# First attention of a four-layer kernel: channel projections as 64x64 quarters, the exponent ahead of the values' copy, key projection behind the transposes

## The diff under test

The block-diagonal weight w_diag becomes w_quad, which holds the 64x64 weight in all four quarters. Each channel projection becomes four 64x64 products of 256 columns: the result's partitions are then 2 halves of the positions x 64 channels, and its two banks are the two items. kpad and vpad hold one padded row of 256 positions per item, so their evacuations become three copies each: the main one and two halos that cross from one half's partitions to the other's. The q projection takes the upper 256 columns of both o_ps banks and k, v and output the lower ones. Item and half thus change roles: half h of a pass is now item h of the pair. On ScalarE exp stands ahead of keep_values in both halves, and out_evacuate waits for the next q projection. On TensorE the output and q projections stand between chunks of v_proj, project_k behind the last bank of transposes, turn_values(p, 1) behind two chunks of v_proj, and several waits move. The context tile ctx_t has one buffer in place of two.

```diff
 PITCH = 64
-PADDED = D - STRETCH + PITCH
+ITEM = D // 2
+PADDED = ITEM - STRETCH + PITCH
...
-        ctx_t = al.sb("ctx_t", [P, 2, D])
+        ctx_t = al.sb("ctx_t", [P, D])
...
         wvl = al.sb("wvl", [P, KT, GROUPS * DK], F32R)
-        w_diag = al.sb("w_diag", [P, 4, P])
+        w_quad = al.sb("w_quad", [P, 4, P])
...
         qx = al.sb("qx", [P, STRETCHES, QUAD, STRETCH])
-        kpad, vpad = al.sb("kpad", [P, PADDED]), al.sb("vpad", [P, PADDED])
+        kpad, vpad = al.sb("kpad", [P, 2, PADDED]), al.sb("vpad", [P, 2, PADDED])
...
         o_ps = al.ps("o_ps", [P, 2, D])
-        kv_ps = [al.ps("kv_ps0", [P, D]), al.ps("kv_ps1", [P, D])]
+        kv_two = al.ps("kv_ps", [P, 2, D])
+        kv_ps = [kv_two[:, 0], kv_two[:, 1]]
         eff_ps = [bank[:, 0:PAIRS * RANK] for bank in kv_ps]
-        q_ps, k_ps, v_ps = o_ps[:, 1], o_ps[:, 0], o_ps[:, 0]
+        v_ps, out_ps, q_ps = o_ps[:, :, 0:ITEM], o_ps[:, :, 0:ITEM], o_ps[:, :, ITEM:]
...
+        def k_ps(p):
+            return kv_two[:, :, 0:ITEM] if isinstance(p, int) and p == 0 else o_ps[:, :, 0:ITEM]
+        def quarters():
+            for r in range(2):
+                for c in range(2):
+                    yield slice(r * SEQ, r * SEQ + SEQ), slice(c * SEQ, c * SEQ + SEQ), r, c
+        def project(pe, banks, n, moving):
+            for rows, cols, r, c in quarters():
+                last = pe.matmul(banks[cols, r], w_quad[rows, n, cols], moving[rows, c * ITEM:c * ITEM + ITEM],
+                                 start=True, stop=True)
+            return last
+        def padded_parts(pads, banks):
+            low, high = slice(0, SEQ), slice(SEQ, P)
+            return ((pads[:, :, PAD:PAD + ITEM], banks, slice(0, P)),
+                    (pads[high, :, 0:PAD], banks[low, :, ITEM - PAD:], low),
+                    (pads[low, :, PAD + ITEM:ITEM + WIN - 1], banks[high, :, 0:WIN - 1 - PAD], high))
...
-                if not isinstance(p, int) or p >= 2:
-                    sp.wait_ge(s["l0v"], p - 1)
-                    sp.wait_ge(s["ctx_in"], 16 * p)
-                sp.dma_start(tile_of(ctx_t, p % 2), ctx_view[:, ds(p, 1), :].rearrange("p o d -> p (o d)"))\
+                after(sp, s["l0v"], p)
+                sp.dma_start(ctx_t[:], ctx_view[:, ds(p, 1), :].rearrange("p o d -> p (o d)"))\
...
                 sp.dma_start(wv_land(k), a["wv"][k * P:k * P + P, :]).then_inc(wv_in[k], 16)
-            sp.wait_ge(s["ctx_in"], 16)
+            load_wk(1)
             load_ctx(1)
-            load_wk(1)
...
                 for h in range(QUAD):
-                    last = act.activation(qx[:, :, h], q_ps.rearrange("p (i t) -> p i t", t=STRETCH), ACT.Identity,
+                    last = act.activation(qx[:, :, h].rearrange("p (b i) t -> p b i t", b=2),
+                                          q_ps.rearrange("p b (i t) -> p b i t", t=STRETCH), ACT.Identity,
...
                 after(act, s["vt"], 2 * p)
-                act.activation(vpad[:, PAD:PAD + D], v_ps, ACT.Identity, bias=bias[:, 2:3]).then_inc(s["v_ev"], 1)
-            def out_evacuate(p, bank):
+                for pads, values, rows in padded_parts(vpad, v_ps):
+                    last = act.activation(pads, values, ACT.Identity, bias=bias[rows, 2:3])
+                last.then_inc(s["v_ev"], 1)
+            def out_evacuate(p, banks):
...
                 after(act, s["x_add"], p)
-                act.activation(otmp[:], bank, ACT.Identity, bias=gbo[:], scale=gates[:, 0:1]).then_inc(s["o_ev"], 1)
+                act.activation(otmp[:].rearrange("p (b t) -> p b t", b=2), banks, ACT.Identity, bias=gbo[:], scale=gates[:, 0:1]).then_inc(s["o_ev"], 1)
...
                     after(act, s["v_st"], 16 * p)
-                act.activation(vrow[:, h], kv_ps[h][:], ACT.Copy).then_inc(s[f"v{h}_ev"], 1)
+                act.activation(vrow[:, h], kv_ps[h], ACT.Copy).then_inc(s[f"v{h}_ev"], 1)
...
                     keep_turned(p - 1, 1)
+                exp(p, 0)
                 keep_values(p, 0)
-                exp(p, 0)
...
                 if before:
-                    out_evacuate(p - 1, o_ps[:, 0])
+                    if more:
+                        act.wait_ge(s["l0q"], p + 2)
+                    out_evacuate(p - 1, out_ps)
...
                 keep_turned(p, 0)
+                exp(p, 1)
                 keep_values(p, 1)
-                exp(p, 1)
...
             ffn.keep_a(act, eff_ps[1], 3)
-            out_evacuate(PAIRS - 1, s_ps[:, 0])
+            out_evacuate(PAIRS - 1, s_ps[:, 0:2, 0:ITEM])
...
         def _(pool):
-            pool.memset(w_diag[:], 0.0).then_inc(s["zeroed"], 1)
...
             pool.wait_ge(s["small_in"], 16)
-            pool.wait_ge(s["zeroed"], 4)
-            for h in (0, 64):
-                pool.tensor_copy(w_diag[h:h + 64, :, h:h + 64], w4[h:h + 64].rearrange("c (n o) -> c n o", n=4))\
-                    .then_inc(s["diag"], 1)
+            for c in (0, SEQ):
+                pool.tensor_copy(w_quad[:, :, c:c + SEQ], w4.rearrange("c (n o) -> c n o", n=4)).then_inc(s["diag"], 1)
...
                 dve.tensor_tensor(krot[:, h].rearrange("p (b q) -> p b q", q=SEQ),
-                                  kv_ps[h][:].rearrange("p (b q) -> p b q", q=SEQ),
+                                  kv_ps[h].rearrange("p (b q) -> p b q", q=SEQ),
...
                 dve.wait_ge(s["l0k"], p + 1)
-                dve.tensor_scalar(kpad[:, PAD:PAD + D], k_ps, bias[:, 1:2], None, ALU.add).then_inc(s["k_ev"], 1)
+                for pads, keys, rows in padded_parts(kpad, k_ps(p)):
+                    last = dve.tensor_scalar(pads, keys, bias[rows, 1:2], None, ALU.add)
+                last.then_inc(s["k_ev"], 1)
...
             norm.apply(dve, xn[:], x_all[:, 0], 0)
-            dve.wait_ge(s["zeroed"], 3)
+            dve.wait_ge(s["zeroed"], 2)
...
             def k_proj(p, h, part=None):
-                return three_passes(pe, kv_ps[h][:], lambda k: (wh[:, k], wl[:, k]),
+                return three_passes(pe, kv_ps[h], lambda k: (wh[:, k], wl[:, k]),
...
             def v_proj(p, h, part=None):
-                return three_passes(pe, kv_ps[h][:], lambda k: (tokh[:, k], tokl[:, k]),
+                return three_passes(pe, kv_ps[h], lambda k: (tokh[:, k], tokl[:, k]),
...
             def project_q(p):
-                pe.wait_ge(norm.applied, p + 1)
-                pe.matmul(q_ps, w_diag[:, 0], xn[:], start=True, stop=True).then_inc(s["l0q"], 1)
+                project(pe, q_ps, 0, xn).then_inc(s["l0q"], 1)
             def project_k(p):
-                pe.wait_ge(s["ctx_in"], 16 * p + 16)
-                pe.matmul(k_ps, w_diag[:, 1], tile_of(ctx_t, p % 2), start=True, stop=True).then_inc(s["l0k"], 1)
+                project(pe, k_ps(p), 1, ctx_t).then_inc(s["l0k"], 1)
             def project_v(p):
-                pe.matmul(v_ps, w_diag[:, 2], tile_of(ctx_t, p % 2), start=True, stop=True).then_inc(s["l0v"], 1)
-            def project_out(p, bank):
-                pe.wait_ge(s["att"], 2 * p + 2)
-                for h in range(2):
-                    last = pe.matmul(bank[:, h * (D // 2):(h + 1) * (D // 2)], w_diag[:, 3],
-                                     att[:, h].rearrange("p e (n c) t -> p n e (c t)", c=2), start=True, stop=True)
+                project(pe, v_ps, 2, ctx_t).then_inc(s["l0v"], 1)
+            def project_out(p, banks):
+                for rows, cols, r, c in quarters():
+                    last = pe.matmul(banks[cols, r], w_quad[rows, 3, cols],
+                                     att[rows, c].rearrange("p e (n c) t -> p n e (c t)", c=2), start=True, stop=True)
...
                         last = pe.matmul(s_ps[:, g, slot * PITCH:slot * PITCH + SPAN], qx[r, n].rearrange("p h t -> p (h t)"),
-                                         kpad[r, n * STRETCH:n * STRETCH + SPAN], start=True, stop=True)
+                                         kpad[r, h, n % PER_HALF * STRETCH:n % PER_HALF * STRETCH + SPAN],
+                                         start=True, stop=True)
...
-            def turn(p, h):
+            def turn(p, h, banks=range(BANKS)):
                 if isinstance(p, int) and p == 0:
-                    pe.wait_ge(s["zeroed"], 4)
+                    pe.wait_ge(s["zeroed"], 3)
                 pe.wait_ge(s["norm"], 2 * p + h + 1)
-                for b in range(BANKS):
+                for b in banks:
...
                 for b in range(BANKS):
-                    n = (h * PER_HALF + first_of(b)) * STRETCH
-                    last = pe.transpose(o_ps[:, 1, b * P:b * P + P], vpad[:, n:n + P], ident[:])
+                    n = first_of(b) * STRETCH
+                    last = pe.transpose(o_ps[:, 1, b * P:b * P + P], vpad[:, h, n:n + P], ident[:])
...
-            def turned(p, h, more=True):
-                pe.wait_ge(s["vt_ev"], 2 * p + h + (2 if more else 1))
+            def turned(p, h):
+                pe.wait_ge(s["vt_ev"], 2 * p + h + 1)
...
                 after(pe, s["v0_ev"], p)
```

(39 more changed lines are left out.)

## The program it belongs to

```python
def _L0_xattn_ref(x, cond, Wq, bq, Wk, bk, Wv, bv, Wo, bo):   # HEADS 8, WINDOW 16
    q = _pointwise(Wq, bq, x)          # einsum('oc,bct->bot', W, t) + b
    k = _pointwise(Wk, bk, cond)
    v = _pointwise(Wv, bv, cond)
    k = jnp.pad(k, ((0, 0), (0, 0), (pad_left, pad_right)))   # 8 and 7
    v = jnp.pad(v, ((0, 0), (0, 0), (pad_left, pad_right)))
    idx = jnp.arange(T)[:, None] + jnp.arange(W)[None, :]
    k_win = k[:, :, idx].reshape(B, H, hd, T, W)
    v_win = v[:, :, idx].reshape(B, H, hd, T, W)
    dots = jnp.einsum('bhdt,bhdtw->bhtw', q.reshape(B, H, hd, T), k_win) * hd ** -0.5
    out = jnp.einsum('bhtw,bhdtw->bhdt', jax.nn.softmax(dots, axis=-1), v_win)
    return _pointwise(Wo, bo, out.reshape(B, C, T))

x = x + tanh(g_xattn[0]) * _L0_xattn_ref(_layernorm(x), ctx, ...)
x = x + tanh(g_ffn[0])   * _L0_ffn_ref(_layernorm(x), ...)
x = x + tanh(g_xattn[1]) * _L1_xattn_ref(_layernorm(x), ctx, ctx, mask, ...)
x = x + tanh(g_ffn[1])   * _L1_ffn_ref(_layernorm(x), ...)
```

## Where the time went without the edit

| | before |
|---|---|
| median of 3 | 824.42 us |
| the profiled execution's own time | 826.87 us |
| its span | 825.0 us |
| PE busy | 758.2 us (92%) |
| DVE busy | 568.9 us (69%) |
| ACT busy | 357.2 us (43%) |
| POOL busy | 319.5 us (39%) |

### Profiler output for the unedited kernel

How to read it: one execution, slowest core, us unless ns; L and a number is a source line. 1 busy time by engine, 2 the same in 40 slices (tenths; PEclk the granted TensorE clock), 3 DMA queues, 4 the chain that set the end, 5 groups by cost and what they waited for, 6 DMA issues and landing times. The chain is left out here.

```text
span 825.0 us, 16323 instructions
## 1 busy us (share of the span) xinstructions
PE 758.2 (92%) x6160; PEld 576.2 (70%) x6160; DVE 568.9 (69%) x920; ACT 357.2 (43%) x654; POOL 319.5 (39%) x246
## 2 busy tenths in 40 slices
PE   5899999999979898789999999899999999999995
PEld 2687777777855456567777777677787677677682
DVE  4798879888923765774774964955946947847766
ACT  6656675565624223352444243433433523523321
POOL 2754665456522312551451533424423423513110
PEclk8999999999989999899999999999999999999997
DMA  8432211221109010120310310310302201100002
GB/s 295 169 93 77 76 40 36 76 76 51 52 11 249 2 49 21 29 78 24 103 52 1 102 51 0 112 41 26 127 0 72 81 0 51 51 0 27 1 1 103
DMA packets 35411, 51.65 MB, mean 63 GB/s; under 512 B 5675, under 2 KB 17963, under 8 KB 35379
## 3 DMA queue, kind: packets, MB, share of 16 engines
q1 hardware_dynamic: 35235, 50.93, 19.2%
q10 hardware_dynamic: 144, 0.29, 0.1%
HBM read 40.73 MB, written 10.49 MB: 62 GB/s over the span
## 5 line engine op out<-in xcount | busy, mean ns | idle before, releaser
L1256 POOL TENSOR_TENSOR g_qsw<-g_qsw,att_sinq 128x512 f32<-128x512 f32 x64 | 82.3, 1291 | 212.0 <-ACT g_qsw L1163 212.0
L87 PE MATMUL att_a_ps<-att_xTh,att_wql 128*128 128x512 f32 x256 | 105.6, 413 | 14.3 <-DVE g_qcos L1305 10.0
L1163 ACT ACTIVATE g_qsw<-att_a_ps 64x512 f32<-64x512 f32 x128 | 75.8, 592 | 84.7 <-PE att_a_ps L87 66.8
L87 PE MATMUL att_a_ps<-att_xTh,att_wqh 128*128 128x512 f32 x256 | 101.0, 394 | 0.0
L87 PE MATMUL att_a_ps<-att_xTl,att_wqh 128*128 128x512 f32 x256 | 100.6, 393 | 0.0
L87 PE MATMUL att_a_ps<-g_woh,g_ol 128*128 128x512 f32 x224 | 89.7, 400 | 1.8 <-POOL g_wol L1262 1.8
L87 PE MATMUL att_a_ps<-g_woh,g_oh 128*128 128x512 f32 x224 | 89.2, 398 | 0.0
L87 PE MATMUL att_a_ps<-g_wol,g_oh 128*128 128x512 f32 x224 | 89.1, 398 | 0.0
L1305 DVE TENSOR_TENSOR g_qcos<-att_a_ps,att_cosq 128x512 f32<-128x512 f32 x64 | 44.1, 689 | 59.4 <-ACT g_qsw L1163 59.3
L1369 DVE SCALAR_TENSOR_TENSOR all_x_all<-att_a_ps,all_small,all_x_all 128x512 f32<-128x512 f32 x64 | 47.8, 747 | 49.2 <-PE att_a_ps L87 49.2
L1188 ACT ACTIVATE g_oh<-g_o_ps 128x512 fp32r<-128x512 f32 x56 | 30.4, 595 | 102.9 <-PE g_o_ps L1490 102.8
(11 more groups left out here) (187 smaller groups left out, 1642.1 us busy)
## 6 DMA issues: line engine op xcount, KB each, us to landing
att_wq_land<-in_wq SPq DMA_DIRECT2D x8, 1024.0 KB, 6.1
att_wo_land<-in_wo SPq DMA_DIRECT2D x8, 1024.0 KB, 5.3
k_scratch<-a_krot SPq DMA_DIRECT2D x8, 512.0 KB, 2.6
v_scratch<-a_vrow SPq DMA_DIRECT2D x8, 512.0 KB, 3.6
att_kT<-k_scratch SPq DMA_DIRECT2D x8, 512.0 KB, 3.8
att_vr<-v_scratch SPq DMA_DIRECT2D x8, 512.0 KB, 3.4
a_ctx_t<-in_ctx SPq DMA_DIRECT2D x8, 256.0 KB, 3.8
a_land<-in_wk SPq DMA_DIRECT2D x8, 256.0 KB, 4.0
```

The lines of the kernel that those rows point to most:

```text
L87: last = pe.matmul(out, w, m, start=(k == 0 and n == 0), stop=(k == k_steps - 1 and n == 2))
L1163: act.activation(qsw[h:h + 64, i % 2], bank("q", i, first)[64 - h:128 - h, :], ACT.Copy)\
L1256: pool.tensor_tensor(t, t, sinq[:].rearrange("p (o q) -> p o q", o=1).broadcast_to([P, D // SEQ, SEQ]), ALU.mult).then_inc(s["qsin"], 1)
```

## A guess before measuring

TensorE was taken to set the pace; 26.4 - 1.4 + 2.4 - 0.8 gave 26.6 us a pass, 26.2 with overlapping stalls. Eight passes save about 1.6 us, start and end about 1.5: 821.5 us, range 813 to 828.

## Timing with the edit

The edit cost 0.81% of the run time.

The changed kernel takes 832.7 us (median of 4, 829.57 to 835.65) against 824.19 us before: ratio 1.0081, 95% interval 1.0062 to 1.0101, so 0.8% slower (the two medians alone are 1.0% apart). The profiled execution took 829.57 us, its span 827.8 us. Single executions of either kernel lie about 3 us from their median. Part of that goes with the granted clock: the four executions of the changed kernel have a mean of 0.983 at 829.57 us and 0.977 at 835.65 us, and the two profiles differ in the later layers (0.93 before and 0.95 after between 300 and 400 us). So the stage is compared by its passes. In the profiles its last output copy starts at 242.13 us before and 248.72 after, 6.6 us later.

What follows compares the result with a forecast made beforehand.

Steps and rivals of the forecast that it cites:

- The waits had been forecast at 2.4 us: TensorE's expected stalls per pass: 1.0 and 0.5 us for the turned-values copies, 0.9 us for the queries' evacuation.
- TensorE sets the pace: In the stage's eight passes TensorE was taken as the limit, busy 25.81 of 26.40 us of a pass.
- Four projections save 1.4 us: On TensorE each projection, as four side-by-side quarters, drops from 0.86 to 0.5 us: 1.4 us a pass, 11.5 over eight.
- The halo copies cost 0.4 us: On ScalarE two small halo operations, an estimated 0.2 us each, come ahead of the copy of the turned values.
- The exponent ahead of the copy costs a stall of 1.0 and one of 0.5 us: TensorE waits before the last key and value chunks for ScalarE's turned-values copy, now behind a 1.50 us exponent.
- 0.9 us lost behind the queries' copies: Before the last transposes TensorE awaits 2.7 us of query evacuation after a 0.8 us output copy, with 2.7 us other work.
- The stalls overlap, so 26.2 instead of 26.6 us: Following the chain through both engines, part of the stalls overlap with each other, giving a pass of 26.2 us.
- The first count, 26.6: Plain sum per pass without overlap of stalls: 26.4 - 1.4 + 2.4 - 0.8 = 26.6 us.
- 0.5 us of gaps are absorbed by the stalls: TensorE's 0.5 us of issue gaps per pass vanish into the new stalls, counted with 0.3 us of a present wait.
- 1.5 us at the start and the end: Two projections at the lower clock before the first scores and the last output projection save together about 1.5 us.
- The other side: If ScalarE waits overlap with TensorE's work, the whole 11.5 us and the start remain: 812 us; faster by over 0.5%, 0.40.

## Looking back

### Why the prediction was wrong

The forecast was a small gain, 821.5 us in a range of 813 to 828, and the kernel became 0.8% slower, 832.7 against 824.2 us. A pass, of which the stage makes eight, went from 26.4 to 27.7 us, not to the 26.2 of the forecast. The outcome comes from longer waits of TensorE on ScalarE in each pass: TensorE's idle time per pass rose from 0.6 to 2.3 us while its busy time fell by only 0.4. The largest single part, and the main cause, is the pair of halo copies on the chain from the values' projection to the copy of the turned values. With the halo copies alone left out, the pass took 26.87 us, which is 0.86 of the 1.31 us that it had grown by, and the kernel 825.8 us against 825.4 for the kernel before. (A pass was still 0.45 us longer than before; the time is level because the end of the stage took 32.6 us in that profile and 36.6 before.) The second part is the wait for the queries' copies. Leaving out two of the four saves 0.89 us a pass in the changed kernel but also 0.64 in the kernel before.

By differences of starts the pass adds up as 26.4 - 1.2 (projections) + 2.5 (new waits: 1.35, 0.90 and 0.25) - 0.5 (waits of the kernel before) + 0.6 (interruptions of TensorE) = 27.8, measured 27.73. The waits had been forecast at 2.4 us, so their sum was right. The steps that failed are that parts of them would hide each other (0.4 us), that they would absorb 0.5 us of gaps, that TensorE's interruptions were put at nothing (0.6 us), and that the projections would save 1.4 us (1.2).

- **TensorE sets the pace: right before, wrong after.** The kernel before kept TensorE busy for 25.8 of 26.4 us. After the change the pass is a ring: the values' projection, ScalarE's padded copies, four transposed copies, the exponent and the values' copy, the last key chunk on TensorE, attend, scores, value chunks, the queries' projection, ScalarE's copies, the last transposes, and round again. What is taken off ScalarE in it comes back as far as TensorE had waited: 0.70 us of halo copies gave 0.82 us, and 1.3 us of query copies gave 0.9. The Trainium skill, TensorEngine Tiling (Array Packing), Performance Considerations, warns that tiling speeds up TensorE but not the copies out of PSUM, which may then set the pace; this trace agrees, with TensorE's idle time up from 0.6 to 2.3 us a pass.
- **Four projections save 1.4 us: the term was too large, and its neighbours were left out.** The quarters took 0.48 to 0.60 us where I had 0.5, a saving of 1.22. TensorE's busy time fell by 0.38 only. Each return to the long products after something else costs about 0.1 us (0.33 us to the next start at 115.87, 0.24 within a series), and so does leaving them for a group of quarters (0.32 us from 114.52 to 114.84). The change breaks the value projections in more places, and the transposes behind a group of quarters take 1.81 us from start to start where they took 1.75. Together that is about 0.6 us a pass. The same 0.1 us follows the 128x128 transposes in the kernel before.
- **The halo copies cost 0.4 us: they cost 0.7 on ScalarE and 0.8 in the pass.** The three values' copies take 1.25 us, and the next copy starts 1.28 us behind them where it started 0.58 us behind one. A halo of 14 or 16 elements in 64 partitions takes 0.27 us by its record. The Trainium skill, ScalarE: Activation LUTs, Rules for kernel authors, budgets about 0.3 us for each operation before any element; the trace agrees.
- **The exponent ahead of the copy costs a stall of 1.0 and one of 0.5 us: the first right as a wait, wrong as a cause; the second wrong.** The waits are 1.2 us by the record and 0.25 by starts. But put back in the changed kernel the order gave 27.88 us a pass and 836.3 us: the first wait vanished and one of 1.3 us for the gathered attention output came in its place. The second did not change at all, since ScalarE waits there for TensorE to turn the values. In the kernel before, where the attention output is asked for later, the early exponent alone cost 12.3 us.
- **0.9 us lost behind the queries' copies: right.** TensorE idles 0.72 us there by the record, and 0.90 us came back when two of the copies went. This wait comes with the layout: queries, keys and output now share both banks, so the key projection has to follow the queries' copies, and the output's copy the queries' projection. The Trainium skill, PSUM — Partial Sum Buffer, PSUM bank collisions raise a hardware error, says that two engines may not touch the same bank and quadrant at once, even at different columns; no run here shows such a collision. With two of the four query copies left out, the changed kernel took 824.3 us, 26.84 us a pass.
- **The stalls overlap, so 26.2 instead of 26.6 us: wrong.** They do not overlap. Without the halos a pass is 0.86 us shorter, without two query copies 0.89, without both 1.78. The first count, 26.6, was nearer, and too low still, by the gaps and the interruptions.
- **0.5 us of gaps are absorbed by the stalls: wrong.** Outside the recorded waits TensorE idled 0.3 us a pass before and 0.4 after, so there were no 0.5 us to absorb and none went.
- **1.5 us at the start and the end: the end gave it by luck, the start did not.** From the v projection at 205.5 us (213.6 after) to the start of the last copy of the output the trace has 36.6 us before and 35.1 after. But the output projection there gives only 0.4 us of it (records of 1.03 and 0.66 us). The sixteen transposes ahead of it took 3.68 us before, at a granted clock of 0.50, and 2.57 after, at 0.74. At the start the first two projections took 2.0 us instead of 3.7, but the first scores then took 3.66 us instead of 2.01, and the second pass reaches its v projection at 47.7 us instead of 47.5.
- **The other side.** What I named as the other side of no change was a larger gain, 812 us. The measured side, a pass that lengthens by more than TensorE saves, I had in my own count at 26.6 us, and gave a slower kernel 14%.

With halos and two query copies both gone, the changed kernel took 817.1 us and 25.95 us a pass; the kernel before with the same query copies gone took 819.4 us and 25.78 us a pass. So even with most of the waits away, the passes of the new form are no shorter. Its time is lower by 2.3 us all the same. In the profiles the end of its stage takes 32.6 against 35.2 us, with TensorE at a granted clock of 1.00 between 225 and 230 us against 0.66. That outweighs the longer passes, and the stage ends 1.1 us earlier. Where the other 1.2 us come from stays open. What each of the moved waits on TensorE is worth by itself was not tried, and the 0.6 us of interruptions are read from the trace and not shown by a run.

### What to carry to other kernels

When one engine is busy for 98% of a loop, work taken from it pays only until the next ring of waits closes: add up the ring through the other engines before counting the gain, with every small copy that the new layout puts on it at its fixed cost (0.35 us on the chain for each halo here). Waits that stand one behind the other on a ring add; they do not hide each other. An order on one engine is good or bad only together with the place where another engine asks for the result, so undo it inside the changed kernel as well as trying it alone.

### What the runs showed that I had not expected

- A recorded idle time can understate a dependence: the kernel before shows 0.27 us of wait behind the queries' copies, and taking two copies out shortened that stretch of the pass by 0.61 us. By starts the wait is 0.43 us (1.29 us from the key projection to the next start where 0.86 is usual), since recorded ends of products run into the next start. Most of the rest lies in the value chunks behind it (3.08 us against 2.96), where no wait is recorded. Differences of starts are the better measure.
- A wait that the profile calls "issue" (0.72 us ahead of the last transposes) was a wait for ScalarE: it went when ScalarE's work was cut.
- A wait of 1.3 us in the kernel with the exponents put back was followed in two of six passes by a drop of TensorE's granted clock, to 0.71 and 0.66 over five microseconds, with products of 0.63 us in place of 0.40; those passes took 1.4 and 1.1 us more than their neighbours. The same wait in the other passes brought no drop.
